# Three load blocks for the first unit and the second rows, a 32-row rotation table, and zeroes set by three engines

## The chip, the cores and the metric

The kernel runs on the 8 cores of one Trainium2 chip. Every core runs the same program on its own 4 of 32 sequences; no core talks to another. The time is that of the slowest core in device microseconds, taken as the median of several runs. Each core has five engines: PE (TensorE, matmuls and transposes), DVE (VectorE), ACT (ScalarE), POOL (GpSimd) and SP (SyncE, which here only issues transfers). SP and ACT each own one queue of transfers; the transfers of both are carried by the core's 16 DMA engines.

## What is computed

Two layers over x (32 sequences of 128 rows, 128 columns) with the context ctx_1024. Each layer is a cross attention of 16 heads of 8 columns with rotary position embedding, then a feed-forward part. The start of the program, of which this document tells, is the layer norm of x and the query and key projections of layer 0 with their rotation:

```python
def _rope(x):
    x1, x2 = (x[..., 0::2], x[..., 1::2])
    r1 = x1 * cos - x2 * sin
    r2 = x1 * sin + x2 * cos
    return jnp.stack([r1, r2], axis=-1).reshape(b, h, s, d)
q = jnp.einsum('bsd,de->bse', layernorm(x), Wq)
k = jnp.einsum('bsd,de->bse', ctx, Wk)
...
```

q, k and v are split into heads, q and k go through `_rope`, and softmax(q k^T / sqrt(8)) v times Wo is added to x. After it come a mixture of 8 experts (layer 0), a windowed attention with biases (layer 1) and a feed-forward part with ternary weights and 8-bit activations.

## The kernel before

Each core has 4 sequences. A unit is one sequence in one layer, so units 0 to 3 are layer 0 and units 4 to 7 layer 1. Every engine's program is a list of calls written out by hand, and engines meet only at semaphores; an engine takes its instructions strictly in that order, so an instruction that waits holds all behind it. PSUM has eight banks, and the table `BANKS` says in which order the products use them; `held_before` waits until the bank's last user is through.

All inputs come in packs: tensors side by side in one array of 128 rows, loaded by one transfer each. The table `PACKS` (line 89) says what lies in which:

```python
"a": (("x0", D), ("ident", 128)),
"b": (("ctx0", S), ("wk0", 2 * D)),
"c": (("rope0", 2 * 128), ("hmask", PER_ROW), ("pick", PER_ROW)),
"q": (("wq0", 2 * D),),
"d": (("x1", D), ("ctx1", S), ("identb", 64)),
"e": (("x2", D), ("x3", D), ("ctx2", S), ("ctx3", S), ("wv0", D)),
```

SP issues a, c, d, f, g, i and three small arrays (line 421); ACT issues b, q, e, j, h (line 1139). Packs f to j hold the weights of the later parts.

The rotation of a projected tensor needs each column and its partner (column e and e ^ 1). The kernel projects twice: with the weights, and with the weights' columns swapped in pairs (`wk0` and `wq0` are 2 * D wide for that). DVE then multiplies both halves with the cosine and the signed sine table at once (`rotate_k` line 1204, `rotate_q` line 1222, from PSUM, 128x256) and adds the two halves (`rotated_k`, `rotated_q`, 128x128). Tables and features lie along the 128 partitions (heads times 8 columns), positions along the free dimension.

Unit 0 goes like this. PE runs nine matmuls on a constant tile (`keep_warm`), then `project_k(0)` (line 640), one more warming matmul, `turn_xn(0)` (the transpose of the normed x that DVE's `normalise(0)` left), two warming ones and `project_q(0)` (line 662). ACT copies the turned x from PSUM (`xnT_out`). DVE zeroes `V[0]` first (`zero_values`, 2112 columns), then takes statistics of x0; POOL computes the inverse deviation (`norm_eps`, `inverse_std`). The rotated keys are spread over four masked copies, on ACT for units 0 and 1 (`mask_keys_act`, line 1003, four instructions of 128x128), on POOL for the others (`mask_keys`). `scores(0)` takes them with the rotated queries, and DVE takes maxima over the scores (`maxima`), which later become the shift in the exponent. POOL zeroes `V[1]` in `constants(2)` and `constants(3)`, and `constants(4)` and `constants(5)` put the ones into `V[0]` and `V[1]`. `spread_pick` writes a small selection matrix.

## Time and profile before

| | us |
|---|---|
| median of 3 runs | 110.79 (110.54 to 111.46) |
| the profiled execution | 110.94 |
| its span, slowest core (core 2) | 108.8 |
| spans of the 8 cores | 107.9 to 108.8 |

| engine | busy us | share of the span |
|---|---|---|
| PE, matmuls | 98.2 | 90% |
| DVE | 72.1 | 66% |
| ACT | 60.1 | 55% |
| POOL | 51.2 | 47% |

The span goes from the first to the last instruction of a core; the time of an execution is a little longer. The busy shares are means over stages with quite different limits. An instruction's row has its start from the span's start, its duration, the engine, the line of the kernel, what it writes and reads, and in brackets how long the engine was idle ahead of it and who ended that. A transfer's row gives the time from its issue until it has landed.

### The profile page before, as it was taken

Reading aid. Unit: us, or ns where it says so; the run is one execution under the profiler, and the core shown is the slowest. Engines: PE = TensorE matmul, PEld = TensorE weight load, DVE = VectorE, ACT = ScalarE, POOL = GpSimd, SP = SyncE. Lnnn points to the kernel's source line nnn. Section 1 sums busy time; section 2 is a strip of 40 time slices with the busy share of each in tenths; the row PEclk is TensorE's granted clock in tenths of the full one; section 3 lists DMA queues with packets and bytes.
Section 4 is the critical chain, followed back from the end, with each engine's and each line's share of the span. In section 5 each row is a group of like instructions: output and inputs, shape, how many; then the busy total and the mean of one; then the engine's idle time right before and its main releaser. Section 6 shows DMA issues by size and latency. Waiting matters only on the chain.

```text
span 108.8 us, 2897 instructions; the slowest of 8 cores (107.9 to 108.8 us)
## 1 busy us (share of the span) xinstructions
PE 98.2 (90%) x1092; PEld 69.2 (64%) x1092; DVE 72.1 (66%) x245; ACT 60.1 (55%) x149; POOL 51.2 (47%) x101
## 2 busy tenths in 40 slices
PE   6999794989999999999999999999799899888860
PEld 2365662575777999989999959594446457431540
DVE  5328998866751605459563779998957408998850
ACT  5041627282599492263665834280586577799950
POOL 8602867008440373959750749903997007190000
PEclk9999999999999999999999999999999999999999
DMA  3998999400000000000000000000000000000012
GB/s 76 178 280 275 322 320 298 109 3 6 0 0 0 6 6 0 0 0 6 0 0 0 0 6 0 3 0 0 6 0 6 0 6 0 3 0 0 0 30 73
DMA packets 2606, 5.49 MB, mean 50 GB/s; under 512 B 288, under 2 KB 1824, under 8 KB 2336
## 3 DMA queue, kind: packets, MB, share of 16 engines
q1 hardware_dynamic: 1872, 2.88, 9.5%
q10 hardware_dynamic: 720, 2.43, 7.5%
q8 instruction: 9, 0.15, 0.5%
q14 instruction: 5, 0.04, 0.1%
HBM read 5.04 MB, written 0.26 MB: 49 GB/s over the span
## 4 chain that ended last, share of the span: by engine, by line
PE 49%; DVE 21%; issue 9%; POOL 9%; ACT 5%; DMA 4%; DVEq 0%; POOLq 0%; ACTq 0%
PE PS L876 12%; PE PS L891 11%; DVE nmax L1242 6%; PE PS L725 4%; PE PS L787 4%; DMA pack_b<-in_pack_b 4%; PE PS L757 3%; POOL Qmasked L496 3%; PE PS L658 2%; ACT P L1051 2%; PE PS L675 2%; DVE absmax L1428 2%; DVE stats L1177 1%; POOL fw1q L543 1%; PE PS L862 1%
## 5 line engine op out<-in xcount | busy, mean ns | idle before, releaser
L1242 DVE TENSOR_REDUCE nmax<-PS 128x8 f32<-128x1024 f32 x16 | 19.1, 1217 | 3.9 <-PE PS L725 3.8
L1092 ACT ACTIVATE hid<-PS,pack_f 128x128 f32<-128x128 f32 (+1 forms) x48 | 16.5, 404 | 8.6 <-PE PS L876 8.4
L1051 ACT ACTIVATE P<-PS 128x1024 f32<-128x1024 f32 x16 | 15.9, 1029 | 5.4 <-PE PS L768 5.4
L876 PE MATMUL PS<-xgT,pack_g 128*128 128x128 f32 (+1 forms) x96 | 16.8, 312 | 0.0
L891 PE MATMUL PS<-pack_h,hid 128*128 128x128 f32 x128 | 16.7, 276 | 0.0
L464 POOL TENSOR_SCALAR var_eps<-moments 128x1 f32<-128x1 f32 x16 | 3.6, 227 | 27.4 <-DVE moments L1182 27.2
L891 PEld LDWEIGHTS PS<-pack_h,hid 128*128 128x128 f32 x128 | 15.6, 192 | 0.2
L876 PEld LDWEIGHTS PS<-xgT,pack_g 128*128 128x128 f32 x96 | 13.8, 191 | 0.8
L725 PE MATMUL PS<-Kmasked,Q 32*128 32x512 f32 x64 | 9.1, 639 | 1.9 <-DVE nmax L1242 1.5
L473 POOL TENSOR_TENSOR rstd<-var_eps,minus_half 128x1 f32<-128x1 f32 x16 | 9.0, 568 | 0.6
L757 PE MATMUL PS<-Qmasked,K 32*128 32x512 f32 x64 | 9.0, 633 | 0.1
L496 POOL TENSOR_TENSOR Qmasked<-Q,pack_c 128x512 f32<-128x512 f32 x8 | 8.2, 1038 | 1.0 <-DVE Q L1236 1.0
L787 PE MATMUL PS<-P,V 128*32 128x128 f32 x256 | 8.4, 276 | 0.0
L994 ACT COPY xnT<-PS 128x128 f32<-128x128 f32 x8 | 2.1, 265 | 10.7 <-PE PS L623 10.6
L612 PE MATMUL PS<-warm 128*128 128x512 bf16 x16 | 6.5, 540 | 1.0 <-POOL warm L437 1.0
L787 PEld LDWEIGHTS PS<-P,V 128*32 128x32 f32 x256 | 6.4, 109 | 1.1 <-issue 0.3
L1349 DVE SCALAR_TENSOR_TENSOR pack_e<-PS,comb,pack_e 128x128 f32<-128x128 f32 x16 | 5.5, 346 | 2.1 <-PE PS L891 1.8
L485 POOL TENSOR_TENSOR Kmasked<-K,pack_c 128x512 f32<-128x512 f32 x6 | 6.2, 1038 | 0.4 <-DVE K L1219 0.4
L504 POOL TENSOR_TENSOR ktmp<-kbias,pack_j 128x512 f32<-128x512 f32 x2 | 2.5, 1271 | 6.5 <-ACT kbias L1018 6.5
L1349 DVE SCALAR_TENSOR_TENSOR pack_a<-PS,comb,pack_a 128x128 f32<-128x128 f32 x8 | 2.8, 345 | 4.1 <-PE PS L891 4.0
L768 PEld LDWEIGHTS PS<-mT,pick 32*128 32x128 bf16 x128 | 2.8, 93 | 4.3 <-issue 4.3
L1060 ACT COPY oT<-PS 128x256 f32<-128x256 f32 x8 | 3.0, 376 | 3.9 <-PE PS L787 3.9
(175 smaller groups left out, 192.9 us busy)
## 6 DMA issues: line engine op xcount, KB each, us to landing
pack_g<-in_pack_g SPq DMA_DIRECT2D x1, 1024.0 KB, 13.1
pack_h<-in_pack_h ACTq DMA_DIRECT2D x1, 1024.0 KB, 16.5
pack_j<-in_pack_j ACTq DMA_DIRECT2D x1, 706.5 KB, 12.6
pack_i<-in_pack_i SPq DMA_DIRECT2D x1, 512.0 KB, 16.6
pack_e<-in_pack_e ACTq DMA_DIRECT2D x1, 320.0 KB, 7.1
fb<-in_fb SPq DMA_DIRECT2D x1, 256.0 KB, 16.3
out_x<-yout SPq DMA_DIRECT2D x4, 64.0 KB, 2.2
pack_f<-in_pack_f SPq DMA_DIRECT2D x1, 212.0 KB, 7.1
```

Source lines behind the costliest of these rows:

```text
L473: pool.tensor_tensor(rstd[:, ln, s:s + 1], var_eps[:, ln, s:s + 1], minus_half[:, :], ALU.pow).then_inc(rstd_ready[ln], 1)
L496: pool.tensor_tensor(Q4[u % 4][:, :, :], Q[u][:, :].unsqueeze(1).broadcast_to([128, PER_ROW, 128]), hmask.unsqueeze(2).broadcast_to([128, ...
L612: pe.matmul(bank(*use)[:, 0:512], warm[:, :], warm[:, :].unsqueeze(1).broadcast_to([128, 4, 128]), start=True, stop=True)
L725: mm = pe.matmul(into[r], Q[u][row_group(r), :], K4[u][row_group(r), :, :], start=(L == 0), stop=True, skip_group_check=True)
L757: pe.matmul(into[r], K[L][row_group(r), s, :], Q4[u % 4][row_group(r), :, :], start=(L == 0), stop=False, skip_group_check=True)
L787: mm = pe.matmul(bank("o", u)[32 * i:32 * i + 32, 128 * p:128 * p + 128], V[L][:, s, first:first + 32], P[u % 4][:, h, :], start=(a == 0), ...
L876: mm = pe.matmul(bank("hid", g, e)[:, c * n * 128:(c + 1) * n * 128], w1[:, e, c * 128:(c + 1) * 128], xgT[g][:, :, :], start=True, stop=T ...
L891: mm = pe.matmul(bank("y", g, e)[:, b * 128:(b + 1) * 128], hid[expert(g, e) % HID_BUFFERS][:, c, b, :], w2[:, e, c, :], start=(c == 0), s ...
L1051: act.activation(P[u % 4][:, 8 * p:8 * p + 8, :], bank("turned", u, p).rearrange("p (h q) -> p h q", h=8), ACT.Exp).then_inc(exp_ready, 1)
L1092: act.activation(hid[expert(g, e) % HID_BUFFERS][:, c, 0:n, :], bank("hid", g, e)[:, c * n * 128:(c + 1) * n * 128].rearrange("p (b q) -> ...
L1242: dve.tensor_reduce(nmax[:, u, 8 * p:8 * p + 8], bank("max", u, p).rearrange("p (h k) -> p h k", h=8), AX.X, ALU.max, negate=True).then_in ...
L1349: dve.scalar_tensor_tensor(x, bank("y", g, e)[:, b * 128:(b + 1) * 128], comb[:, first + b, e:e + 1], x, ALU.mult, ALU.add).then_inc(m_y_a ...
```

## The change

Layer 0's query and key tables for unit 0 are projected once. The partner's column comes from a lane exchange on DVE behind the multiplication (`partner_k`, `partner_q`, 128x128), and the third step subtracts instead of adding. All other units still use the swapped weights, which now come in packs d and v. The rotation table of layer 0 is loaded as 32 rows into every fourth partition of a zeroed tile (`angles_in`, on ACT, behind a wait for `zero_angles` on DVE) and spread to 128 by a lane exchange (`spread_angles`, 128x256). The packs are cut anew: a has the masks too, b has ctx0 and both first weights, c and q are gone, v has the second half of e. Of `V[0]` DVE zeroes three quarters and POOL one; of `V[1]` ACT copies three quarters from `V[0]` and POOL zeroes one. The key mask of unit 0 is shared by ACT (two of four instructions) and POOL (`mask_half`). Two warming matmuls are gone.

```diff
 PACKS = {
-    "a": (("x0", D), ("ident", 128)),
-    "b": (("ctx0", S), ("wk0", 2 * D)),
-    "c": (("rope0", 2 * 128), ("hmask", PER_ROW), ("pick", PER_ROW)),
-    "q": (("wq0", 2 * D),),
-    "d": (("x1", D), ("ctx1", S), ("identb", 64)),
-    "e": (("x2", D), ("x3", D), ("ctx2", S), ("ctx3", S), ("wv0", D)),
+    "a": (("x0", D), ("ident", 128), ("hmask", PER_ROW), ("pick", PER_ROW)),
+    "r": (("angles", 2 * 128),),
+    "b": (("ctx0", S), ("wk0", D), ("wq0", D)),
+    "d": (("x1", D), ("ctx1", S), ("wk0_partner", D)),
+    "e": (("x2", D), ("x3", D), ("identb", 64)),
+    "v": (("ctx2", S), ("ctx3", S), ("wv0", D), ("wq0_partner", D)),
...
+PARTNER = [lane ^ 1 for lane in range(32)]
+APART = 32 // DH
+SAME_ANGLE = [APART * (lane % DH) for lane in range(32)]
...
-            for p in "acdfgi":
+            for p in "adefgi":
...
-                if i == 5:
                     if unseen(pool, consts_set, ZEROS_SET):
                         pool.wait_ge(consts_set, ZEROS_SET)
-                buffer, value = [(msplit[:, :, :].bitcast(F32), 0.0), (absmax[:, :, :], 1.0), (V[1][:, 0:2, :], 0.0), (V[1][:, 2:4, :], 0.0),
+                if i in (4, 5):
+                    if unseen(pool, v1_zeroed, 1):
+                        pool.wait_ge(v1_zeroed, 1)
+                buffer, value = [(msplit[:, :, :].bitcast(F32), 0.0), (absmax[:, :, :], 1.0), (V[0][:, 3, :], 0.0), (V[1][:, 0, :], 0.0),
...
+            def mask_half(u):
+
+                if unseen(pool, loaded["a"], 16):
+                    pool.wait_ge(loaded["a"], 16)
+                if unseen(pool, k_ready, u + 1):
+                    pool.wait_ge(k_ready, u + 1)
+                at, n = slice(HALF_ON_ACT, PER_ROW), PER_ROW - HALF_ON_ACT
+                pool.tensor_tensor(K4[u][:, at, :], K[0][:, u, :].unsqueeze(1).broadcast_to([128, n, 128]),
+                                   hmask[:, at].unsqueeze(2).broadcast_to([128, n, 128]), ALU.mult
+                                   ).then_inc(k4_half, 1)
...
-            inverse_std(0, 0); constants(4); norm_eps(0, 1); inverse_std(0, 1); norm_eps(0, 2); inverse_std(0, 2)
+            inverse_std(0, 0); constants(4); mask_half(0); norm_eps(0, 1); inverse_std(0, 1); norm_eps(0, 2); inverse_std(0, 2)
...
-                for i in range(2):
+                for i in range(2 if j else 1):
                     at = bank("k", j)[:, i * n * 128:(i + 1) * n * 128]
...
-                for i in range(2):
-                    mm = pe.matmul(bank("q", u)[:, i * 128:(i + 1) * 128], wq[L][:, i, :], xnT[u % 2][:, :],
+                for i in range(2 if u else 1):
+                    mm = pe.matmul(bank("q", u)[:, i * 128:(i + 1) * 128], wq[L][i], xnT[u % 2][:, :],
...
-            keep_warm(9, "xn", 0); project_k(0); keep_warm(1, "xn", 0); turn_xn(0); keep_warm(2, "q", 0); project_q(0)
+            keep_warm(8, "xn", 0); project_k(0); keep_warm(1, "xn", 0); turn_xn(0); keep_warm(1, "q", 0); project_q(0)
...
+            def angles_in():
+
+                act.wait_ge(angles_zeroed, 1)
+                act.dma_start(packs["r"][0:128:APART, :], t["pack_r"]).then_inc(loaded["r"], 16)
+
+            def zero_values_of_layer1():
+
+                act.wait_ge(v_zeroed, 1)
+                act.copy(V[1][:, 1:4, :], V[0][:, 0:3, :]).then_inc(v1_zeroed, 1)
...
-                for i in range(PER_ROW):
+                for i in range(PER_ROW if u else HALF_ON_ACT):
...
-            first_table(); second_queue("bqejh"); xnT_out(0); mask_keys_act(0); xnT_out(1); mask_keys_act(1); xnT_out(2)
+            first_table(); angles_in(); second_queue("bvjh"); zero_values_of_layer1(); xnT_out(0); mask_keys_act(0); xnT_out(1); mask_keys_act(1); xnT_out(2)
...
+            def zero_angles():
+                dve.memset(angles, 0.0).then_inc(angles_zeroed, 1)
+
             def zero_values():
-                dve.memset(V[0][:, :, :], 0.0).then_inc(v_zeroed, 1)
+                dve.memset(V[0][:, 0:3, :], 0.0).then_inc(v_zeroed, 1)
+
+            def spread_angles():
+
+                if unseen(dve, loaded["r"], 16):
+                    dve.wait_ge(loaded["r"], 16)
+                dve.stream_shuffle(rope0[:, :, :].rearrange("p a t -> p (a t)"), angles, SAME_ANGLE).then_inc(rope_ready, 1)
...
+                if u == 0:
+                    both = bank("q", u)[:, 0:128].unsqueeze(1).broadcast_to([128, 2, 128])
                 dve.tensor_tensor(qtmp[u % 2][:, :, :], both, rope[L], ALU.mult).then_inc(q_turning, 1)
+
+            def partner_q():
+
+                if unseen(dve, q_turning, 1):
+                    dve.wait_ge(q_turning, 1)
+                dve.stream_shuffle(qbias[0][:, 0, :], qtmp[0][:, 1, :], PARTNER).then_inc(q_partner, 1)
...
+                if u == 0:
+                    if unseen(dve, q_partner, 1):
+                        dve.wait_ge(q_partner, 1)
+                    dve.tensor_tensor(Q[u][:, :], qtmp[u][:, 0, :], qbias[0][:, 0, :], ALU.subtract
+                                      ).then_inc(q_ready, 1)
+                    return
```

`partner_k` and the branch for j == 0 in `rotate_k` and `rotated_k` are built like those of the queries.

The order of instructions at the start of ACT (the lines are `first_table`, then the transfers' issues, then `xnT_out` and `mask_keys_act`), before:

```order
L984 ACTIVATE first_exp<-first_exp 128x2 [waits consts_small]
L979 DMA pack_b<-in_pack_b 128x384
L979 DMA pack_q<-in_pack_q 128x256
L979 DMA pack_e<-in_pack_e 128x640
L979 DMA pack_j<-in_pack_j 128x1413
L979 DMA pack_h<-in_pack_h 128x2048
L994 COPY xnT<-PS 128x128 [waits xnT_ps]
L1010 ACTIVATE Kmasked<-K,pack_c 128x128 [waits k_ready,loaded_c]
```

and now:

```order
L1028 ACTIVATE first_exp<-first_exp 128x2 [waits consts_small]
L1018 DMA pack_r<-in_pack_r 32x256 [waits angles_zeroed]
L1013 DMA pack_b<-in_pack_b 128x384
L1013 DMA pack_v<-in_pack_v 128x512
L1013 DMA pack_j<-in_pack_j 128x1413
L1013 DMA pack_h<-in_pack_h 128x2048
L1023 COPY V<-V 128x1584 [waits v_zeroed]
L1038 COPY xnT<-PS 128x128 [waits xnT_ps]
L1054 ACTIVATE Kmasked<-K,pack_a 128x128 [waits k_ready,loaded_a]
```

A wait and a transfer now stand ahead of pack_b, and a copy ahead of the first turned x.

The start of DVE, before:

```order
L1164 MEMSET V 128x2112
L1177 BN_STATS stats<-pack_a 128x6 [waits loaded_a]
L1182 BN_AGGR moments<-stats 128x2 [waits stats_ready0]
L1187 TENSOR_SCALAR xn<-pack_a,moments,rstd 128x128 [waits rstd_ready0]
L1210 TENSOR_TENSOR ktmp<-PS,pack_c 128x256 [waits loaded_c,k_ps]
L1219 TENSOR_TENSOR K<-ktmp 128x128 [waits k_turning]
L1231 TENSOR_TENSOR qtmp<-PS,pack_c 128x256 [waits q_ps]
L1177 BN_STATS stats<-pack_d 128x6 [waits loaded_d]
L1236 TENSOR_TENSOR Q<-qtmp 128x128 [waits q_turning]
```

and now, from the first instruction to the first Q but one row:

```order
L1208 MEMSET pack_r 128x256
L1211 MEMSET V 128x1584
L1230 BN_STATS stats<-pack_a 128x6 [waits loaded_a]
L1235 BN_AGGR moments<-stats 128x2 [waits stats_ready0]
L1217 STREAM_SHUFFLE rope<-pack_r 128x256 [waits loaded_r]
L1240 TENSOR_SCALAR xn<-pack_a,moments,rstd 128x128 [waits rstd_ready0]
L1264 TENSOR_TENSOR ktmp<-PS,rope 128x256 [waits rope_ready,k_ps]
L1276 STREAM_SHUFFLE kbias<-ktmp 128x128 [waits k_turning]
L1285 TENSOR_TENSOR K<-ktmp,kbias 128x128 [waits k_partner]
L1304 TENSOR_TENSOR qtmp<-PS,rope 128x256 [waits q_ps]
L1310 STREAM_SHUFFLE qbias<-qtmp 128x128 [waits q_turning]
L1230 BN_STATS stats<-pack_d 128x6 [waits loaded_d]
```

Three exchanges and one memset have come in; behind the last row shown stands Q, which waits for the exchange ahead of the statistics. From there on DVE's order is the old one.

The start of PE, before:

```order
L612 MATMUL PS<-warm 128x512 x8
L658 MATMUL PS<-pack_b 128x128 [waits loaded_b]
L658 MATMUL PS<-pack_b 128x128
L612 MATMUL PS<-warm 128x512
L623 MATMUL PS<-pack_a,xn 128x128 [waits xn_ready,loaded_a]
L612 MATMUL PS<-warm 128x512 x2
L675 MATMUL PS<-xnT,pack_q 128x128 [waits xnT_sb,loaded_q]
L675 MATMUL PS<-xnT,pack_q 128x128
```

and now:

```order
L640 MATMUL PS<-warm 128x512 x7
L686 MATMUL PS<-pack_b 128x128 [waits loaded_b]
L640 MATMUL PS<-warm 128x512
L651 MATMUL PS<-pack_a,xn 128x128 [waits xn_ready,loaded_a]
L640 MATMUL PS<-warm 128x512
L706 MATMUL PS<-xnT,pack_b 128x128 [waits xnT_sb]
```

One projection of each pair is gone, and the wait for pack_q with it. (In both, one more warming matmul with the wait for its constant stands ahead of the first row.)

## Rows read from the trace of the kernel before

**Rows 1.** Spans and mean granted TensorE clock, two of the eight cores.
```profile
core 2: 108.8 us, clock 1.000
core 4: 108.0 us, clock 1.000
```

**Rows 2.** Chain that ended last, core 2: start us, us, what.
```profile
1.11 3.98 DMA pack_b<-in_pack_b
5.12 1.22 PE PS L658 x4
...
7.43 0.70 PE PS L675 x4
8.15 0.42 DVE qtmp L1231
...
15.82 2.30 DVE nmax L1242 x2
```

**Rows 3.** Transfers of core 2: issuer, size, us from issue to landing.
```profile
pack_b<-in_pack_b ACTq DMA_DIRECT2D x1, 192.0 KB, 4.0
...
pack_a<-in_pack_a SPq DMA_DIRECT2D x1, 128.0 KB, 2.1
pack_q<-in_pack_q ACTq DMA_DIRECT2D x1, 128.0 KB, 5.5
```

**Rows 4.** Timeline of core 2, first issues on ACT and DVE's first instruction.
```profile
1.11 0.40 ACTq L979 DMA_DIRECT2D pack_b<-in_pack_b  x1
...
1.24 1.82 DVE L1164 MEMSET V<- 128x2112 f32 x1 [1.24 <-PEq L1573]
...
2.99 0.45 ACTq L979 DMA_DIRECT2D pack_h<-in_pack_h  x1
```

**Rows 5.** Timeline, PE; the last row is of core 6.
```profile
0.98 4.02 PE L612 MATMUL PS<-warm 128*128 128x512 bf16 x9 [0.98 <-POOL warm L437]
...
6.14 0.63 PE L612 MATMUL PS<-warm 128*128 128x512 bf16 x1
6.57 0.42 PE L623 MATMUL PS<-pack_a,xn 128*128 128x128 f32 x1
...
4.55 0.61 PE L658 MATMUL PS<-pack_b 128*128 128x128 f32 x4
```

**Rows 6.** Timeline of core 2, DVE up to the first maximum.
```profile
4.51 0.35 DVE L1187 TENSOR_SCALAR xn<-pack_a,moments,rstd 128x128 f32<-128x128 f32 x1 [1.08 <-POOL rstd L473]
...
6.38 0.42 DVE L1210 TENSOR_TENSOR ktmp<-PS,pack_c 128x256 f32<-128x256 f32 x1 [1.53 <-PE PS L658]
...
6.84 0.29 DVE L1219 TENSOR_TENSOR K<-ktmp 128x128 f32<-128x128 f32 x1
...
8.49 0.28 DVE L1177 BATCH_NORM_STATS2 stats<-pack_d 128x6 f32<-128x128 f32 x1
8.70 0.28 DVE L1236 TENSOR_TENSOR Q<-qtmp 128x128 f32<-128x128 f32 x1
...
10.73 1.19 DVE L1242 TENSOR_REDUCE nmax<-PS 128x8 f32<-128x1024 f32 x1
```

**Rows 7.** Stretches of core 2: busy time by engine, clock, DMA share, GB/s.
```profile
2.00:2.50 0.50, 0.50 (x3) 0.15 (x1) 0.50 (x1) 0.21 (x2) 0.50 (x1) 1.00 0.93 250
...
3.50:4.00 0.50, 0.50 (x3) 0.20 (x2) 0.00 (x0) 0.00 (x0) 0.36 (x3) 1.00 1.18 108
```

**Rows 8.** Timeline of core 4, the first maximum on DVE.
```profile
10.22 1.19 DVE L1242 TENSOR_REDUCE nmax<-PS 128x8 f32<-128x1024 f32 x1
```

**Rows 9.** The transfer of pack_b on core 4, then on core 5.
```profile
pack_b<-in_pack_b ACTq DMA_DIRECT2D x1, 192.0 KB, 2.6
...
pack_b<-in_pack_b ACTq DMA_DIRECT2D x1, 192.0 KB, 4.2
```

**Rows 10.** Costliest groups: line, engine, form, count, busy us, mean ns.
```profile
L1051 ACT ACTIVATE P<-PS 128x1024 f32<-128x1024 f32 x16 | 15.9, 1029 | 5.4 <-PE PS L768 5.4
...
L485 POOL TENSOR_TENSOR Kmasked<-K,pack_c 128x512 f32<-128x512 f32 x6 | 6.2, 1038 | 0.4 <-DVE K L1219 0.4
```

More of the change, by code:

```diff
@@ L128, in build @@
         ctxT = [packed(f"ctx{s}") for s in range(B)]
-        wq, wk, wv = [split("wq0", 2), split("wq1", 2)], [split("wk0", 2), split("wk1", 2)], [packed("wv0"), packed("wv1")]
-        rope = [split("rope0", 2), split("rope1", 2)]
+        wv = [packed("wv0"), packed("wv1")]
+        wq = [[packed("wq0"), packed("wq0_partner")], [split("wq1", 2)[:, i, :] for i in range(2)]]
+        wk = [[packed("wk0"), packed("wk0_partner")], [split("wk1", 2)[:, i, :] for i in range(2)]]
+        angles = packed("angles")
+        rope0 = sb("rope0", [128, 2, 128])
+        rope = [rope0[:, :, :], split("rope1", 2)]
         ident, iota, hmask, picksmall, wg = (packed(name) for name in ("ident", "iota", "hmask", "pick", "wg"))
@@ L270, in build @@
         k_ps = sem("k_ps")
+        angles_zeroed = sem("angles_zeroed")
+        rope_ready = sem("rope_ready")
+        k_partner = sem("k_partner")
+        q_partner = sem("q_partner")
+        k4_half = sem("k4_half")
         k_turning = sem("k_turning")
@@ L654, in project_k @@
                         pe.wait_ge(used, times)
-                for i in range(2):
+                for i in range(2 if j else 1):
                     at = bank("k", j)[:, i * n * 128:(i + 1) * n * 128]
                     for b in range(n):
-                        mm = pe.matmul(at[:, b * 128:(b + 1) * 128], wk[L][:, i, :], ctxT[first + b], start=True,
+                        mm = pe.matmul(at[:, b * 128:(b + 1) * 128], wk[L][i], ctxT[first + b], start=True,
                                        stop=True, skip_group_check=True)
@@ L679, in project_v @@
             def project_v(L):
-                for p in "bde":
+                for p in "bdv":
                     if unseen(pe, loaded[p], 16):
@@ L1207, in rotate_k @@
                     dve.wait_ge(k_ps, j + 1)
-                if unseen(dve, loaded["cj"[L]], 16):
-                    dve.wait_ge(loaded["cj"[L]], 16)
+                if unseen(dve, rope_ready, 1):
+                    dve.wait_ge(rope_ready, 1)
+                if j == 0:
+                    dve.tensor_tensor(ktmp[j][:, :, :], bank("k", j)[:, 0:128].unsqueeze(1).broadcast_to([128, 2, 128]),
+                                      rope[L], ALU.mult).then_inc(k_turning, 1)
+                    return
                 dve.tensor_tensor(ktmp[j][:, :, :].rearrange("p a (b t) -> p a b t", b=n),
@@ L1213, in rotate_k, with partner_k @@
                                   ).then_inc(k_turning, 1)
+            def partner_k():
+                if unseen(dve, k_turning, 1):
+                    dve.wait_ge(k_turning, 1)
+                dve.stream_shuffle(kbias[0][:, 0, :], ktmp[0][:, 1, :], PARTNER).then_inc(k_partner, 1)
             def rotated_k(j):
@@ L1218, in rotated_k @@
                     dve.wait_ge(k_turning, j + 1)
+                if j == 0:
+                    if unseen(dve, k_partner, 1):
+                        dve.wait_ge(k_partner, 1)
+                    dve.tensor_tensor(K[L][:, 0, :], ktmp[j][:, 0, :], kbias[0][:, 0, :], ALU.subtract
+                                      ).then_inc(k_ready, 1)
+                    return
                 dve.tensor_tensor(K[L][:, first:first + n, :].rearrange("p b t -> p (b t)"), ktmp[j][:, 0, :],
@@ L1551 @@
         "fw2": [a["L1_ffn_W2"].T.reshape(FC, 128, D).transpose(1, 0, 2)],
-        "rope0": [consts["rope"][:, 0]], "rope1": [consts["rope"][:, 1]],
+        "angles": [np.tile(consts["rope"][:DH, 0].reshape(DH, -1), (4, 1))], "rope1": [consts["rope"][:, 1]],
         **{name: [consts[name]] for name in ("ident", "identb", "mask", "hmask", "pick", "iota")},
@@ L1563, in pack @@
         rows = {**words, **{f"x{s}": [x[s]] for s in range(B)}, **{f"ctx{s}": [c[s]] for s in range(B)}}
+        if p == "r":
+            return rows["angles"][0]
         return np.concatenate([part.reshape(128, -1) for name, _ in PACKS[p] for part in rows[name]], 1)
```

54 lines of the change are left out of this document (33 added, 21 removed).

## Prediction

> **What bounds the kernel now.** I read the span of each core first: the slowest core takes 108.8 us, another 108.0 us, both with the TensorE clock granted in full [rows 1]. The profiled execution counts 110.94 us, so 2.1 us lie around the span; the median of the runs is 110.79 us. The change touches only the start of the program, so next I read the first pieces of the chain that ended last, in order of time [rows 2]. The reader is to see who owns each microsecond up to 18.1 us: the transfer of pack_b until 5.1 us, the first key projection on PE, the turn of the first unit, the first query projection at 7.43, and from 8.15 us DVE almost without a gap until the maxima of units 1 and 2 end at 18.1 us. Behind that the chain goes through ready data and PE, so whatever is won or lost before 8.15 us should come out at the end one for one. Two cores bear this out: the first maximum starts at 10.73 us on the slowest core [rows 6] and at 10.22 us on core 4 [rows 8], 0.51 us apart; their spans differ by 0.8 us in the same direction [rows 1].
>
> The table of transfers [rows 3] says what the start waits for. On core 2 pack_a lands 2.1 us after its issue at 0.73, that is at 2.83; pack_b, issued at 1.11 [rows 4], after 4.0 us, at 5.11; pack_q, issued 0.43 behind it, after 5.5 us, at 7.04. So PE gets keys at 5.1 us and query weights at 7.0 us.
>
> **The change, part by part.** *When pack_b is issued.* This speaks against the change. ScalarE issues pack_b first now, at 1.11 us. Afterwards it first waits for DVE to zero the target of the rotation angles, then issues pack_r, then pack_b. DVE's first memset starts at 1.24 us and takes 1.82 us for 2112 columns [rows 4]; 256 columns by that rate are 0.22 us, with a fixed part about 0.3, so pack_r goes at 1.6 us. The issues on ScalarE follow one another in (2.99 - 1.11)/4 = 0.47 us [rows 4], so pack_b goes at about 2.05 us: 0.94 us later than before.
>
> *When pack_b lands.* It has less company: 32 KB ahead of it on its queue and 132 + 192 KB on SP's, and neither pack_c nor pack_q beside it. But the rate is uneven: 250 GB/s at 2.0 to 2.5 us, 108 GB/s at 3.5 to 4.0 us with the DMA engines as busy as they can be [rows 7], and pack_b now falls wholly into the slow part. From both sides: with pack_a's latency of 2.1 us plus 0.3 us for a third more bytes and the slower stretch it lands at 4.5; with the latencies that pack_b has today on cores 4 and 5, 2.6 and 4.2 us [rows 9], at 4.65 and 6.25. I take 3.3 us, a little under the middle because pack_c is gone: 5.35 us on the slowest core. Before it was 5.11 there. So the transfer itself gives back 0.25 us. The Trainium skill, DMA: Bandwidth & Descriptors, section "Anatomy of one DMA", states a fixed cost of about 2 us plus bytes over 436 GB/s (given there for the software path), by which pack_b would be in at about 2.05 + 2.0 + 0.45 = 4.5 us. Its 2 us agree with pack_a here; pack_b's own 4.0 us do not.
>
> *From pack_b to the first query product.* Before, 5.12 to 8.15 is 3.03 us on core 2. After it the key projection is one matmul instead of two and needs no pack_q. The pieces: on core 2 four records of L658 take 1.02 us until the warming matmul behind them starts at 6.14, and that one 0.43 until the turn at 6.57 [rows 5]. That is the lower level of 1.2 GHz (512 columns in 0.43 us), though the granted clock reads 1.00. On core 6 the same four take 0.61 with their drain [rows 5], the upper level of 2.4 GHz, to which PE had risen behind a row of warming matmuls. Half of the records: 0.51 us at the lower level, 0.22 at the upper; the warming matmul 0.43 or 0.22. Then turn to query projection is 7.43 - 6.57 = 0.86 us (0.7 at the upper level), and the projection to DVE's start 0.72 now [rows 2], less two of four records of 0.11: 0.50. Sum 0.51 + 0.43 + 0.86 + 0.50 = 2.3 us at the lower level, 0.22 + 0.22 + 0.70 + 0.50 = 1.65 at the upper. I take the middle, 1.95, as the clock rises somewhere in this stretch: a gain of 3.03 - 1.95 = 1.1 us. No wait for pack_q is counted in it: it was in at 7.04, and the query projection followed only at 7.43.
>
> *The lane exchange on DVE.* The trace has no shuffle. The nearest rows are the 128x128 addition, 0.28 us, and the 128x256 product, 0.42 us [rows 6]. A 128x128 shuffle cannot cost less than its place in a pipeline (0.2 us, as from stats at 8.49 to Q at 8.70) nor, I take it, more than the 256-column product. It also makes the pipeline wait: the exchange starts 0.46 us behind qtmp (as K at 6.84 behind ktmp at 6.38), where the filler, the second unit's statistics, started after 0.34 [rows 6]. The order is then qtmp, exchange, stats, Q; Q starts about 0.9 us behind qtmp instead of 0.55. So +0.35 us on the chain, between 0.3 and 0.5, and as everything behind it on DVE (moments, the second unit's rotation, the maxima) is packed, none of it is hidden. The one for the keys costs the same 0.35, but lies between 6.0 and 7.2 us, where DVE waits for the query product (now 1.0 us idle ahead of qtmp); at the upper clock level this cover is just used up. The spread of the angles, 256 columns, 0.3 to 0.5 us, lies in DVE's wait of 1.08 us for rstd ahead of normalise(0) at 4.51 [rows 6], given pack_r in by about 1.6 + 2.2 = 3.8; if it is late it holds normalise(0), which then has a cover of about 1 us until the turn. The Trainium skill, VectorE: DVE Perf Modes, section "Rules for kernel authors", puts any permutation of 2048 columns at about 2400 ns; in proportion 0.15 us for 128 columns plus a fixed part, which would make the term about 0.3.
>
> *Edits at no cost, with their cover.* Zeroing the second layer's values moves to a ScalarE copy of 1584 columns; by the 1.03 us of a 1024-column activation [rows 10] 1.6 us, from the last issue (2.99 + 0.94 + 0.45 = about 4.0 us [rows 4]) to 5.6. Ahead of it is idle time; behind it waits xnT_out(0), due at pack_b + 0.94 + 0.3 = 6.6 us (5.8 at the upper level). Without this cover each 0.1 us is one on the chain. GpSimd's constants(4) now waits for that copy, and the half mask behind it (half of 1.04 us [rows 10]) for the keys at about 7.0; it ends at 7.5, and the first scores need it at 8.5 or later. ScalarE's own share of that mask is halved, off the chain too. Queue order: the second unit's pack_d is now directly behind pack_a on SP, pack_e behind it; pack_v is third on ScalarE's, issued at 2.5, and first needed by the third key projection near 10.4 us, as its predecessor pack_e was.
>
> *Sum on core 2:* +0.25 (pack_b) - 1.1 (one matmul each, no pack_q) + 0.35 (exchange) = -0.5 us, so the first maximum starts at about 10.2 us instead of 10.73. As any of eight cores can now be the one with the late pack_b, I give 0.1 back: 0.4 us. Profiled 110.94 - 0.4 = 110.5, median 110.79 - 0.4 = 110.4 us. I call faster and slower what differs by over 1% (1.1 us), about what a measurement of this kernel can tell from no change.
>
> **The rivals.** *A, pack_b early:* the emptier queues give pack_a's latency and it lands at 4.5 to 4.7 on all cores, with the clock up. Then ScalarE's copy (end 5.6) sets the turned unit: 5.6 + 0.27 + 0.14 = 6.0 for the query projection, qtmp at 6.5, exchange and packed DVE 2.58 + 0.35: first maximum 9.45, 1.3 us earlier, 109.5 us. For it: core 4's 2.6 us [rows 9]. Against: the 108 GB/s in just that stretch [rows 7]. The rule of the Trainium skill, DMA: Bandwidth & Descriptors, named above, speaks for A.
> *B, slower, pack_b late:* the place is ScalarE's queue. The issue 0.94 us later is not made up. The point from which it decides: pack_b + 1.95 + 2.93 = 10.73, pack_b at 5.85 us (5.5 at the lower level, 6.15 at the upper), a latency of 3.8 us. With the worst latency of today, 4.2 us [rows 9], it lands at 6.25: +0.4 us, 111.2 us. Against it: half the bytes it competed with are gone.
> *C, the clock:* eight warming matmuls instead of nine end at about 4.55 us, and PE then idles until pack_b. If PE stays at 1.2 GHz until the scores, the sum is that of the lower level, and four score matmuls take twice their 1.14 us; DVE covers about 0.7 us of it: about 0.35 + 0.5 us on top of the forecast, 111.2 us.
> *D, no effect at the end:* the start moves by 0.4 but the slowest core is another one, whose first maximum moved less: 110.8 us.
>
> **How the numbers follow.** The forecast (-0.1 to -0.8 us) 0.50, A 0.17, B 0.17, C 0.05, D 0.11. Predicted 110.4 us. The forecast's own range is 110.0 to 110.7; with A, B, C and D the range reaches from 109.5 to 111.2 us. Faster by over 1% needs 109.7: most of A, 0.15. Slower by over 1% needs 111.9, which only B with several tenths more or C would give: 0.04. Within 1%: 0.81.
>
> **What would show it.** In the changed profile: pack_b's issue at about 2.05 and landing near 5.35 us; one matmul and 0.5 us or less between it and the warming one; qtmp at pack_b + 1.95; Q 0.9 us behind qtmp; the copy of V on ScalarE over before xnT; no DMA named ahead of the third key projection; first maximum near 10.3. It is wrong if pack_b lands before 4.8 or after 5.9, if a shuffle takes over 0.5 us, or if ScalarE's copy ends the idle time ahead of xnT.

## The result, and the profile after

The changed kernel takes **114.31 us** (median; 114.10 to 114.48) against 110.79 us: ratio **1.0321 [1.0262, 1.038]**, 3.5 us slower. The forecast was 110.4 us in a range from 109.5 to 111.2. Here and below the median counts every execution of a kernel, while a ratio and its interval leave out the slow ones (one die slower than the other, or over 1.5 per cent above the kernel's fastest), so a ratio is not always the quotient of the two medians.

The spans of the changed kernel, the slowest and the fastest of its eight cores, answer to [rows 1]:

```profile
core 1: 112.5 us, clock 0.996
core 5: 108.8 us, clock 0.994
```

The chain that ended last, core 1 (start us, us, what), against [rows 2]:

```profile
1.74 6.59 DMA pack_b<-in_pack_b
8.37 0.80 PE PS L686 x2
10.23 0.72 PE PS L706 x2
10.96 0.85 PE PS L640 x2
11.81 0.85 PE PS L686 x4
13.11 1.08 PE PS L759 x8
14.22 0.93 DVE nmax L1327
```

The transfer of pack_b ends at 8.3 us instead of 5.1, and the first maximum starts at 14.22 instead of 10.73: +3.49 us, for +3.7 us of span. What lies behind the start of the first maximum is as long as before on every core: span less that start is 97.5 to 98.1 us in the kernel before and 97.4 to 98.3 in the changed one. So the loss lies ahead of the first maximum. Worked out on this chain: pack_b to PE +3.25 (8.37 for 5.12); from there to the first query product 2.63 us for 3.03, -0.40; from the query product to the first maximum 3.22 us for 2.58, +0.64.

The transfers of core 1 (issuer, size, us from issue to landing) against [rows 3]:

```profile
pack_d<-in_pack_d SPq DMA_DIRECT2D x1, 192.0 KB, 2.5
pack_b<-in_pack_b ACTq DMA_DIRECT2D x1, 192.0 KB, 6.6
pack_e<-in_pack_e SPq DMA_DIRECT2D x1, 160.0 KB, 3.6
pack_a<-in_pack_a SPq DMA_DIRECT2D x1, 132.0 KB, 2.1
...
pack_r<-in_pack_r ACTq DMA_DIRECT2D x1, 32.0 KB, 3.0
```

The timeline of core 1, issues of both queues and the engines up to the first scores, against [rows 4] to [rows 6]:

```profile
0.85 0.27 DVE L1208 MEMSET pack_r<- 128x256 f32 x1 [0.85 <-PEq L1661]
...
0.98 3.60 PE L640 MATMUL PS<-warm 128*128 128x512 bf16 x8 [0.98 <-POOL warm L452]
...
1.15 0.55 ACTq L1018 DMA_DIRECT2D pack_r<-in_pack_r  x1
1.16 0.43 SPq L437 DMA_DIRECT2D pack_d<-in_pack_d  x1
...
1.63 0.42 SPq L437 DMA_DIRECT2D pack_e<-in_pack_e  x1
...
1.74 0.57 ACTq L1013 DMA_DIRECT2D pack_b<-in_pack_b  x1
...
3.79 1.51 ACT L1023 COPY V<-V 128x1584 f32<-128x1584 f32 x1 [1.57 <-issue]
...
4.15 0.44 DVE L1217 STREAM_SHUFFLE rope<-pack_r 128x256 f32<-128x256 f32 x1
...
8.37 0.80 PE L686 MATMUL PS<-pack_b 128*128 128x128 f32 x2 [3.79 <-DMA pack_b<-in_pack_b]
...
8.96 0.63 PE L640 MATMUL PS<-warm 128*128 128x512 bf16 x1
...
11.00 0.42 DVE L1304 TENSOR_TENSOR qtmp<-PS,rope 128x256 f32<-128x256 f32 x1 [0.71 <-PE PS L706]
...
11.46 0.29 DVE L1310 STREAM_SHUFFLE qbias<-qtmp 128x128 f32<-128x128 f32 x1
...
11.86 0.27 DVE L1318 TENSOR_TENSOR Q<-qtmp,qbias 128x128 f32<-128x128 f32 x1
```

Read the issues of both engines as one list: a 0.73, r 1.15, d 1.16, e 1.63, b 1.74. Before it was a 0.73, b 1.11. pack_b went from second place to fifth; 516 KB are issued ahead of it where there were 128. PE then waits 3.79 us for it. The same lines on core 5, the fast one:

```profile
6.59 0.49 PE L686 MATMUL PS<-pack_b 128*128 128x128 f32 x2 [2.01 <-DMA pack_b<-in_pack_b]
...
8.28 0.42 DVE L1304 TENSOR_TENSOR qtmp<-PS,rope 128x256 f32<-128x256 f32 x1
```

Here pack_b lands at 6.54, the same two matmuls take 0.49 us instead of 0.80 (the level of 2.4 GHz against that of 1.2, though the granted clock reads 1.00 in both stretches), the query product follows at +1.7 us, and the first maximum starts at 11.28. The eight warming matmuls ahead took 3.6 us on all eight cores, the lower level; six cores are at that level behind the wait too. Two suspects, then: when pack_b lands, and PE's level behind the wait.

### The profile page after: what moved, and what is told of

The parts are those of the page before. It is cut to its first block, busy times and chain, and to the rows that moved or that the text cites. A ratio compares the mean times of both kernels' runs of the same rounds, so it can differ in the third digit from the quotient of the medians.

```text
span 112.5 us, 2893 instructions; the slowest of 8 cores (108.8 to 112.5 us)
## 1 busy us (share of the span) xinstructions
PE 98.1 (87%) x1086; PEld 69.1 (61%) x1086; DVE 73.9 (66%) x252; ACT 61.0 (54%) x148; POOL 50.9 (45%) x102
## 4 chain that ended last, share of the span: by engine, by line
PE 50%; DVE 19%; issue 9%; POOL 8%; DMA 6%; ACT 5%; DVEq 0%; POOLq 0%; ACTq 0%
PE PS L910 12%; PE PS L925 11%; DVE nmax L1327 6%; DMA pack_b<-in_pack_b 6%; PE PS L759 5%; PE PS L821 4%; PE PS L791 3%; POOL Qmasked L524 3%; PE PS L686 2%; PE PS L640 2%; PE PS L706 2%; ACT P L1095 2%; DVE absmax L1513 2%; POOL fw1q L571 1%; PE PS L896 1%
## 5 line engine op out<-in xcount | busy, mean ns | idle before, releaser
L910 PEld LDWEIGHTS PS<-xgT,pack_g 128*128 128x128 f32 x96 | 13.8, 191 | 0.8
L524 POOL TENSOR_TENSOR Qmasked<-Q,pack_a 128x512 f32<-128x512 f32 x8 | 8.2, 1039 | 2.0 <-DVE Q L1321 2.0
L1038 ACT COPY xnT<-PS 128x128 f32<-128x128 f32 x8 | 2.1, 264 | 12.2 <-PE PS L651 12.2
L502 POOL TENSOR_TENSOR Kmasked<-K,pack_a 128x512 f32<-128x512 f32 x6 | 6.2, 1040 | 0.4 <-DVE K L1288 0.4
## 6 DMA issues: line engine op xcount, KB each, us to landing
pack_j<-in_pack_j ACTq DMA_DIRECT2D x1, 706.5 KB, 12.9
```

The costliest lines, as they stand in the source:

```text
L524: pool.tensor_tensor(Q4[u % 4][:, :, :], Q[u][:, :].unsqueeze(1).broadcast_to([128, PER_ROW, 128]), hmask.unsqueeze(2).broadcast_to([128, ...
L910: mm = pe.matmul(bank("hid", g, e)[:, c * n * 128:(c + 1) * n * 128], w1[:, e, c * 128:(c + 1) * 128], xgT[g][:, :, :], start=True, stop=T ...
```

## The experiments

Each is compared with the kernel before on the same chip; an edit is against the changed kernel unless it says otherwise. The first four ran on a chip where the kernel before took 112.68 us (median), the next four on one with 110.70, the last four (with the repeat of the long warming) on one with 110.93. A wait for `consts_set` is a delay only: GpSimd counts it up as it sets constants.

**Put pack_b first again on ScalarE.**

```diff
-first_table(); angles_in(); second_queue("bvjh"); ...
+first_table(); second_queue("b"); angles_in(); second_queue("vjh"); ...
```

> Theory QUEUE ORDER: a transfer lands in the order of issue over both queues, and pack_b is late because pack_a, pack_r, pack_d and pack_e (516 KB) were issued ahead of it. With pack_b issued first on ScalarE, before the wait for the zeroed angles (1.1 us), it lands 2.6 to 4.2 us after its issue as before the change, at 4.0 to 5.3 us; the first maximum starts near 10 us and the time falls from 114.3 to 110.5 or below, unless pack_r, now behind pack_b, is in so late (about 5.5) that it holds the first unit's normalisation on DVE. Theory SMALL TRANSFER: the 32-row transfer into every fourth partition is slow in itself (3.0 to 4.6 us for 32 KB) and holds what is behind it on ScalarE's queue. It expects the same of pack_b, but pack_r still takes 3 us or more and pack_v behind it becomes late (over 8 us from its issue). Theory CLOCK (the loss is mostly PE at its lower level): time stays above 112.

113.89 us, 1.0188 [1.0082, 1.0295]. pack_b, issued at 1.10, lands at 4.2 to 6.2 us (median 5.05), but the table, issued at 1.56, now lands at 6.7 to 7.8, and DVE's timeline (core 1) shows who waits, ahead of normalise(0):

```profile
6.82 0.01 DVE L1217 LOAD_MASK_SELECT rope<-pack_r  x1 [3.10 <-DMA pack_r<-in_pack_r]
```

The late transfer is then another one: the condition that the expectation named, with the table in even later than its 5.5 us. By these ratios more than half of the loss stays, though the interval is wide.

**Hold SP's pack_d and pack_e back**, pack_b left where the change puts it.

```diff
 for p in "adefgi":
+    if p == "d":
+        sp.wait_ge(consts_set, 3)
```

> The changed kernel, with the sync engine holding pack_d and all behind it until GpSimd has zeroed its first quarter of the values (about 2.2 us), so that pack_r and pack_b (issued 1.74) stand ahead of pack_d and pack_e in time but pack_b is still behind pack_r on its own queue. QUEUE ORDER expects pack_b 2.6 to 3.5 us after its issue, at 4.4 to 5.2 us, and the time 110 to 111.5 us. SMALL TRANSFER expects pack_r still at 3 to 4.6 us and pack_b still at 4.8 us or more from its issue, time 113 or above.

112.96 us, 1.01 [0.9994, 1.0206]. pack_d goes at 2.21 and pack_e at 2.60; pack_b, issued at 1.74 as in the changed kernel, lands at 5.1 to 6.6 us (median 5.89) instead of 6.5 to 8.3 (7.44; 8.0 on this chip, in the run with long warming, which has the change's issues). Nothing ahead of it on its own queue changed: 352 KB on the other queue, behind it instead of ahead, are worth 1.6 to 2.1 us. That is less than expected (4.4 to 5.2 us), and the ratio's interval reaches down to no loss at all.

**No small table ahead of pack_b, but a late issue.**

```diff
-first_table(); angles_in(); second_queue("bvjh"); ...
+first_table(); act.wait_ge(consts_set, 1); second_queue("b"); angles_in(); second_queue("vjh"); ...
```

> The changed kernel with pack_b ahead of pack_r on ScalarE's queue, but issued at the same time as in the changed kernel (behind a wait for GpSimd's first memset, 1.7 us). QUEUE ORDER: pack_d and pack_e are still ahead in time, so pack_b still takes 4.8 to 6 us from its issue, lands near 7.0 us and the time stays near 114 us (a tenth or two less for pack_r's 32 KB). SMALL TRANSFER: with pack_r behind it pack_b takes 3 to 4 us, lands near 5.2, and the time is 111 to 112.

115.83 us, 1.0377 [1.0263, 1.049]. pack_b goes at 1.70 with the table behind it, and lands at 6.3 to 7.8: far from the 5.2 us expected if the small table were slow in itself, and near the 7.4 of the changed kernel. So the table is not what makes it late; that it costs some tenths is not excluded, as the median is 7.2 against 7.4 there and 8.0 in the long warming on this chip. Later than before are also the table (7.3 to 8.8) and pack_v, which is now issued behind the 1 MB of pack_g and lands at 13.4 to 14.5; their shares of the extra loss I did not separate.

**Keep PE busy until pack_b is there.**

```diff
-keep_warm(8, "xn", 0); project_k(0); ...
+keep_warm(18, "xn", 0); project_k(0); ...
```

> The changed kernel with 18 instead of 8 warming matmuls ahead of the first key projection, so that PE works until pack_b is in (7.0 to 8.3 us) and is at its upper level from there on. Nothing else is touched. If PE's lower level costs what the rows show on core 1 (projections and warming matmuls of the first unit 0.43 instead of 0.22 us a piece, about 1.3 us up to the first maximum), the time falls by 1.0 to 1.5 us to about 113; if all of the loss is the late pack_b, it stays at 114.3.

112.78 us, 1.0076 [1.0031, 1.012]. Its profiled execution took 115.12 us and the other ten 112.38 to 112.98, so I repeated the kernel on another chip:

> The changed kernel with 18 warming matmuls once more, on the chip of this group, since the kernel before was slower than elsewhere in the first group (112.7 against 110.7 us). From its spans, 1.6 us shorter than those of the changed kernel, 1.015 to 1.020 of the kernel before, where the changed kernel has 1.032. If the first reading (1.008) was right, 1.005 to 1.010.

112.25 us, 1.014 [1.0063, 1.0217]. The timeline of core 1 of the repeat, pack_b in at 7.54:

```profile
0.98 6.56 PE L640 MATMUL PS<-warm 128*128 128x512 bf16 x18 [0.98 <-POOL warm L452]
...
7.57 0.49 PE L686 MATMUL PS<-pack_b 128*128 128x128 f32 x2
...
9.26 0.42 DVE L1304 TENSOR_TENSOR qtmp<-PS,rope 128x256 f32<-128x256 f32 x1
...
10.46 1.14 PE L759 MATMUL PS<-Kmasked,Q 32*128 32x512 f32 x8
```

pack_b is as late as ever (6.6 to 8.1), but the query product comes 1.7 us behind it, the scores 1.2 us behind that, and the first maximum 4.7 to 4.8 us behind pack_b on all eight cores, where the changed kernel took 4.7 to 6.9. Eighteen warming matmuls at the lower level, 0.43 us each, would be 7.7 us; they took 6.56, as PE came up to its upper level some way into the row (on this core at about 6 us). So here the ten more do not keep the level up, they bring it up: the row of eight ends at 4.6 us. They give back 1.8 to 2.4 of the 3.2 per cent.

**The changed kernel once more**, as the yardstick on the second chip.

> The changed kernel once more, as the yardstick of this group on its chip. All theories: pack_b lands 4.8 to 6.6 us after its issue at 1.74, near 7.4 us, and the time is 1.5 to 3.5% above that of the kernel before.

114.25 us, 1.0318 [1.0265, 1.037]. pack_b lands at 6.2 to 8.9 us (median 7.9), and the first maximum starts at 12.9 to 15.5.

**The exchange alone**, in the kernel before: one projection of the first keys and queries, two exchanges, all transfers as before.

```diff
-for i in range(2):
+for i in range(2 if j else 1):
...
+def partner_q():
...
+    dve.stream_shuffle(qbias[0][:, 0, :], qtmp[0][:, 1, :], PARTNER).then_inc(q_partner, 1)
```

> The kernel before with one part of the change alone: unit 0 projects once and takes its partner columns by lane exchange; packs, queues, zeroes and warming are as before. My term: the exchange puts 0.35 us (0.3 to 0.5) between qtmp and Q, and one projection less takes 0.2 us off the product's end, while pack_q still holds the query projection at 7.0 us: 0 to 0.2 us slower than the kernel before, 1.000 to 1.002 of it. If the exchange were the cause of the loss, this one would be 2 to 3% slower.

111.41 us, 1.0044 [1.0009, 1.008], with a longest span no longer than before's (in the profiled execution, the fastest of twelve at 110.06 us):

```profile
core 3: 108.0 us, clock 0.997
```

The exchange is not where 3 per cent go.

**No small table at all**: the full table of 128 rows, loaded by SP behind pack_a, without zeroing and spread.

```diff
-for p in "adefgi":
+for p in "ardefgi":
...
-first_table(); angles_in(); second_queue("bvjh"); ...
+first_table(); second_queue("bvjh"); ...
```

> The changed kernel without the 32-row table: all 128 rows of it are loaded into their place, by the sync engine right behind pack_a (issue 1.16, 128 KB), so nothing is zeroed, awaited or spread for it, and ScalarE issues pack_b first at 1.10 us. QUEUE ORDER: only pack_a is ahead of pack_b, as in the kernel before, so it lands at 3.7 to 5.3 us; the single projections and the missing pack_q then give back 0.6 to 1.0 us against the kernel before less 0.35 for the exchange: 0.3 to 0.8 us faster than before, 0.993 to 0.997 of it, and over 2.5 us faster than the changed kernel. SMALL TRANSFER agrees here. A theory by which the exchange, the shared zeroes or the smaller warming cost the time expects no better than 1.01 of the kernel before.

116.15 us, 1.0436 [1.0373, 1.0499]: the expectation fell. pack_b lands at 3.8 to 6.3, as hoped, and the query product is there at 6.1 to 8.3. But without the wait for the table ScalarE issues pack_j (706 KB) at 2.02, ahead of pack_e at 2.11, and pack_e lands at 11.3 to 13.6 instead of 5.2 to 6.4. The statistics that need it stand ahead of the first maximum in DVE's order, and the first maximum starts 0.4 to 0.6 us behind its landing on every core, at 11.9 to 14.1. My edit had made the same mistake as the change, with another pair. Not all of the loss lies there: seven cores take another 98.4 to 100.1 us behind that start, where the kernel before takes 97.5 to 98.1. On core 5 the mean granted clock from 10 to 20 us is 0.71:

```profile
10.00:20.00 10.00, 5.40 (x30) 4.74 (x32) 5.34 (x15) 2.50 (x8) 3.40 (x5) 0.71 0.85 275
```

**The small table on SP**, pack_b first on ScalarE, the spread behind normalise(0).

```diff
+if p == "d":
+    sp.wait_ge(angles_zeroed, 1)
+    sp.dma_start(packs["r"][0:128:APART, :], t["pack_r"]).then_inc(loaded["r"], 16)
 sp.dma_start(packs[p][:, :], t[f"pack_{p}"]).then_inc(loaded[p], 16)
...
-... angles_in(); second_queue("bvjh"); ...
+... second_queue("bvjh"); ...
```

> The changed kernel with the 32-row table issued by the sync engine between pack_a and pack_d (behind the same wait for the zeroed angles, which is over by then), pack_b first on ScalarE at 1.10 us, and the spread of the angles behind the first unit's normalisation on DVE. QUEUE ORDER: pack_b lands at 3.7 to 5.3 us, pack_r (issued 1.16, behind pack_b) at 4.5 to 5.5, which the keys need at pack_b + 0.5: little or no wait. Time 0.5 to 1.0 us below the kernel before, level with or a little better than the one with the full table, as pack_d lands earlier. SMALL TRANSFER: pack_r still takes over 3 us and pack_d behind it on the sync engine's queue becomes late (after 7.5 us), so the second unit waits and the time is level with the kernel before or above.

114.68 us, 1.0333 [1.0286, 1.038]. pack_b lands at 3.6 to 4.3; pack_e, again behind pack_j (2.35 against 2.00), at 12.2 to 13.8. This expectation fell as well. The loss is that of the changed kernel, with an early pack_b: the late pack_e puts the first maximum at 12.7 to 14.2, as the late pack_b put it at 11.3 to 14.3.

**The full table with pack_j held back** (the edit is against the full table).

```diff
-first_table(); second_queue("bvjh"); ...
+first_table(); second_queue("b"); act.wait_ge(consts_set, 1); second_queue("vjh"); ...
```

> The kernel full_table, in which pack_v and pack_j (706 KB) went out ahead of pack_d and pack_e and those landed at 7.1 to 8.2 and 11.3 to 13.6 us, with one wait more: ScalarE issues pack_b at 1.10 us and the rest only from 1.7 us on, so the order of issue over both queues is a, b, table, d, v, e, j. QUEUE ORDER: pack_b lands at 3.7 to 5.3 us, pack_d by 6.5, pack_v by 8, pack_e by 9 us, in this order; PE waits for none of them for long, the first maximum starts at 9.2 to 9.8 us instead of 10.1 to 10.7, and the time is 0.5 to 1.0 us below the kernel before (0.991 to 0.995 of it). The rival ORDER IS NOT ALL (the new packs, the shared zeroes or the exchange cost the time themselves) expects 1.01 or more.

115.92 us (114.04 to 116.24). No ratio was worked out; the two executions that one would count took 114.04 and 114.69 us, some 3 per cent above the kernel before. The repair missed, by hundredths: core 4's timeline, then its transfers.

```profile
2.08 0.46 ACTq L1012 DMA_DIRECT2D pack_j<-in_pack_j  x1
2.11 0.45 SPq L436 DMA_DIRECT2D pack_e<-in_pack_e  x1
...
11.81 0.29 DVE L1215 BATCH_NORM_STATS2 stats<-pack_e 128x6 f32<-128x128 f32 x1 [2.10 <-DMA pack_e<-in_pack_e]
```

```profile
pack_j<-in_pack_j ACTq DMA_DIRECT2D x1, 706.5 KB, 9.3
...
pack_e<-in_pack_e SPq DMA_DIRECT2D x1, 160.0 KB, 9.7
```

pack_j is issued 0.03 us ahead of pack_e on the other queue, and pack_e lands 0.4 us behind it, at 11.8. As with the full table, seven cores also take longer behind the start of the first maximum, 99.0 to 100.4 us, at a mean granted clock of 0.967 to 0.985.

**The small table on SP with pack_j held back by two constants more** (the edit is against the small table on SP).

```diff
-first_table(); second_queue("bvjh"); ...
+first_table(); second_queue("b"); act.wait_ge(consts_set, 3); second_queue("vjh"); ...
```

> The kernel r_sp with the same repair: pack_b first on ScalarE, the rest of its queue from about 2.2 us on, so the order is a, b, 32-row table, d, v, e, j. QUEUE ORDER: as in the kernel ordered, 96 KB less ahead of pack_d; level with it. SMALL TRANSFER: the 32-row table was in at 5.5 to 6.2 us on seven of eight cores in r_sp, 1.7 us or more behind pack_b, while the full one came 0.15 to 0.35 us behind it; if that holds here, the key rotation starts at 6.0 to 6.8 instead of 5.3 us and the kernel is up to 0.5 us slower than ordered.

**110.39 us, 0.9943 [0.9908, 0.9978]: ahead of both kernels, of the kernel before by 0.6 per cent.** Core 4, its slowest:

```profile
2.35 0.43 SPq L440 DMA_DIRECT2D pack_e<-in_pack_e  x1
2.58 0.46 ACTq L1016 DMA_DIRECT2D pack_j<-in_pack_j  x1
...
8.21 0.29 DVE L1228 BATCH_NORM_STATS2 stats<-pack_d 128x6 f32<-128x128 f32 x1 [0.84 <-DMA pack_d<-in_pack_d]
8.23 0.49 PE L689 MATMUL PS<-pack_d,pack_b 128*128 128x128 f32 x2 [1.23 <-DMA pack_d<-in_pack_d]
...
10.45 0.29 DVE L1228 BATCH_NORM_STATS2 stats<-pack_e 128x6 f32<-128x128 f32 x1 [0.34 <-DMA pack_e<-in_pack_e]
```

Against the run with the small table on SP only the places of pack_j and pack_v differ, now behind pack_e and pack_d: pack_e lands at 8.2 to 10.5 instead of 12.2 to 13.8, pack_d at 6.6 to 8.2 instead of 8.0 to 9.5, and 3.9 per cent lie between the two ratios. The table lands at 4.0 to 5.0, 0.2 to 1.3 us behind pack_b. What is waited for now is pack_d (8.24 on core 4, 6.6 to 7.9 on the others), whose key projection stands ahead of the first scores on PE; on core 4 the statistics of pack_e come last, 0.43 us ahead of its first maximum at 10.88, the latest of the eight. This kernel has every other part of the change, the exchange, the new packs and the shared zeroes, so none of them is the loss.

**The late issue alone**, in the kernel before: neither exchange nor small table, pack_b 0.6 us later and so behind pack_c and pack_d. SP is held ahead of pack_f so that pack_q and pack_e keep their order.

```diff
+        if p == "f":
+            sp.wait_ge(consts_set, 4)
...
-first_table(); second_queue("bqejh"); ...
+first_table(); act.wait_ge(consts_set, 1); second_queue("bqejh"); ...
```

> The kernel before with the suspected cause alone: ScalarE waits for GpSimd's first memset (1.7 us) ahead of pack_b, so pack_c and pack_d stand ahead of it; the sync engine's large packs wait until 3.6 us, so that pack_q and pack_e keep their places. Nothing else is changed. QUEUE ORDER: pack_b lands at 6.3 to 7.2 us instead of 3.7 to 5.3, pack_q behind it by 7.8, the first maximum moves by 1 to 2.5 us and the time is 1 to 2.5% above the kernel before. If 0.6 us of later issue were worth 0.6 us of landing, as in my prediction, pack_b would land at 4.4 to 5.9 us and the time would stay within 0.3%.

114.77 us, 1.0354 [1.027, 1.0438]: the whole loss, without any other part of the change, and more than the 1 to 2.5 per cent expected. pack_b is in at 5.5 to 7.4 us, by the median (6.7) where it was expected, but the first maximum starts 2.8 us later in the median, not 1 to 2.5. pack_b on core 2 (slowest, span 112.7 us) and core 1 (fastest, 108.0):

```profile
pack_b<-in_pack_b ACTq DMA_DIRECT2D x1, 192.0 KB, 5.7
```

```profile
pack_b<-in_pack_b ACTq DMA_DIRECT2D x1, 192.0 KB, 3.8
```

The same program has one core with pack_b at 5.5 us that loses nothing, and one with pack_b at 7.4 whose query product comes 3.7 us behind it instead of 2.3. The first two projections, four records, take 1.22 us there and 0.71 on core 1: the lower level and the upper.

Put together, pack_b over all kernels (median of the eight cores; KB issued ahead of it on both queues):

| kernel | issued at | KB ahead | lands at (median) |
|---|---|---|---|
| before | 1.11 | 128 | 3.7 to 5.3 (4.8) |
| exchange alone | 1.10 | 128 | 3.7 to 5.6 (5.0) |
| small table on SP, pack_j held | 1.10 | 132 | 3.6 to 4.7 (3.8) |
| small table on SP | 1.10 | 132 | 3.6 to 4.3 (3.9) |
| full table | 1.10 | 132 | 3.8 to 6.3 (4.3) |
| full table, pack_j held | 1.10 | 132 | 3.8 to 5.0 (4.7) |
| pack_b first | 1.10 | 132 | 4.2 to 6.2 (5.1) |
| pack_d, pack_e held | 1.74 | 164 | 5.1 to 6.6 (5.9) |
| before, pack_b late | 1.70 | 420 | 5.5 to 7.4 (6.7) |
| table behind pack_b, late | 1.70 | 484 | 6.3 to 7.8 (7.2) |
| changed | 1.74 | 516 | 6.5 to 8.3 (7.4) |
| changed once more | 1.74 | 516 | 6.2 to 8.9 (7.9) |
| long warming, repeat | 1.74 | 516 | 6.6 to 8.1 (7.5) |
| long warming, first | 1.74 | 516 | 6.8 to 9.5 (8.0) |

Of the kernels that issue it at 1.70 to 1.74 us, each with more bytes ahead has it later by the median, though the ranges overlap. On its own queue only 0 or 32 KB stand ahead in all rows.

## Why the prediction was wrong, by its steps

**When pack_b is issued: wrong by 0.3 us, in the change's favour.** DVE's first memset started at 0.85 us, not at the 1.24 of [rows 4], and pack_b went at 1.74 instead of 2.05. The memset itself took 0.27 us (0.3 was said).

**When pack_b lands: this step failed.** It said "less company" and gave 3.3 us from the issue, 5.35 us. It landed at 8.34 on the slowest core, at 7.4 in the median and nowhere before 6.5, past the 5.9 that the prediction gave as its own sign of being wrong. I had taken latencies of a transfer with 128 KB ahead of it [rows 9] for one with 516 KB ahead; pack_e was left out of the count though SP issues it before pack_b, and pack_c's absence was credited although pack_c had been issued *behind* pack_b. The run with pack_d and pack_e held (-1.6 us at the same issue time) and the late issue in the kernel before (1.0354 by itself) show that it is the place in the common order that costs. The Trainium skill, DMA: Bandwidth & Descriptors, section "Queues, rings and completion order", says that SP and ACT feed the same DMA engines, that each engine takes packets from its queue rows in turn, and that a completion increment lands only after every earlier write of that engine, across its queues. The last part fits the trace: pack_b, with only pack_r ahead on its own queue, was in behind pack_e on every core. By turns of even size alone, an estimate, its queue's 32 + 192 KB should have been in before the 484 KB that end with pack_e on the other; the trace disagrees. The same page's section "Anatomy of one DMA" puts a transfer at about 2 us plus its bytes over 436 GB/s (for the software path); the estimate by it is 4.2 us from the true issue time, and the slowest core was 4.1 us later.

**Rivals B and C: the right mechanisms, both too small, and together.** B's price used a worst latency of 4.2 us; in the changed kernel the least was 4.8 and the most 6.6 (4.5 and 7.2 in its second profile), and its "against", half the bytes gone, was false. C was sized at 0.85 us and treated as independent of B, with a chance of 0.05. But they meet in one wait: the warming row ends at 4.6 us at the lower level, and a later pack_b leaves PE idle there for 2.0 to 3.8 us instead of at most 0.8, so B brings C along. Longer warming gives back 1.8 per cent by one pair of ratios (1.0321 to 1.014) and 2.4 by the other (1.0318 to 1.0076), about 2 to 2.7 us; the rest, 0.8 to 1.4 per cent, is pack_b's own lateness net of the gain of one matmul fewer. The pairs are from different chips, so the split is good to some tenths of a per cent.

**From pack_b to the first query product: right at the upper level only.** 1.95 us was said, 1.65 at the upper level and 2.3 at the lower; measured 1.7 on core 5 and in the long warming, 2.0 on core 2, and 2.6 to 2.7 on the other six cores, core 1 among them, where both projections and the warming matmuls between them ran at 1.2 GHz. From there to the first maximum 2.93 us was said and 2.9 to 4.2 measured. In sum I had 1.95 + 2.93 = 4.9 us from pack_b; at the upper level it is 4.7, against 5.6 before on core 2, but the median of the eight cores is 6.0. So taking the middle of the two levels was the second error. The saving of 0.9 us exists at the upper level alone, on one core of eight, and a landing 2.6 us later in the median outweighs it anyway.

**The exchange: right.** 0.29 us for 128 columns, 0.44 for 256; Q starts 0.86 us behind the query product (0.9 was said) instead of 0.55.

**Covers: right, and one not needed.** ScalarE's copy took 1.51 us (1.6) at 3.79 and ended at 5.30, far ahead of the turned unit. The halves of the key mask took 0.69 us on ScalarE and 0.61 on GpSimd, beside other work. The table was said to be in at 3.8 and came at 4.2 to 5.8; it held normalise(0) by some tenths to over a microsecond, which nothing felt, as PE waited for pack_b.

## What to carry to other kernels

Write the issues of all queues into one list by their times, with running bytes, before and after the change, and price a transfer by its place there, not by its own queue or its old latency; a place lost to a 706 KB transfer by hundredths of a microsecond made pack_e 3 to 4 us later here. When the transfer that the matmuls wait for becomes later, count too that PE may come out of the wait at its lower level, and stretch the warming work over the wait: here ten spare matmuls gave back over half of the loss. The change itself was worth having with its order mended: the small table on the queue that has slack, the large transfer nobody needs yet held behind the small one that is needed.
